# Attention and FFN kernel: transposes behind the maxima, statistics a batch ahead, maxima sent before denominators

### What is the reference?

```python
def attn(x):                      # x: 8 batches of 512 rows, 512 wide, float32; 32 heads of 16
    q, k, v = (split_heads(x @ W + b) for W, b in ((Wq, bq), (Wk, bk), (Wv, bv)))
    probs = softmax(einsum('bhqd,bhkd->bhqk', q, k) / sqrt(16))
    return merge_heads(einsum('bhqk,bhkd->bhqd', probs, v)) @ Wo + bo

def ffn(x):                       # weights rounded to float8_e4m3fn, then scaled by channel
    gate = silu(x @ q8(gate_w) * gate_scale)
    up = x @ q8(up_w) * up_scale
    return (gate * up) @ q8(down_w) * down_scale

x = x + layernorm(attn(layernorm(x)))
x = x + layernorm(ffn(layernorm(x)))
```

### What was edited?

The next batch's row transposes (items "x") move from the start of their step to its end, behind the step's four maxima, on TensorE, ScalarE and VectorE alike. Row statistics on VectorE are taken in steps 24 to 30 for the batch after the next; the first turn also keeps statistics in steps 2 to 5 for batch 1. POOL's moments follow in step 0 of the next turn, and ScalarE's normalisations in steps 5, 6, 7 and 13 (first turn: 7, 9, 13, 15). In step 5 POOL splits the keys before it rounds a weight block. On the SyncE queue the copies of the maxima in steps 5, 13, 21 and 29 stand before the copies of the denominators, as they already did in the last turn.

```diff
--- before.py
+++ after.py
@@ -292,9 +292,10 @@
 
     MAXIMA = NH * T
     XT_AT = (11, 12, 14, 16)
-    X_NORM_AT = (8, 9, 13, 15)
+    X_NORM_AT = ((7, 9, 13, 15), (5, 6, 7, 13))
     Y_STATS_AT = (8, 16, 18, 19)
-    X_STATS_AT = (2, 3, 4, 5)
+    X_STATS_AT = (24, 27, 28, 30)
+    FIRST_STATS_AT = (2, 3, 4, 5)
     OTOTAL = 12
     BIAS_AT = (11, 12, 13, 14)
     O_LOW_AT = (7, 9, 15, 17)
@@ -320,7 +321,7 @@
             if b + later < B:
                 out.append((("t", g), b + later))
         if n in XT_AT and b < B - 1:
-            out.insert(0, (("x", XT_AT.index(n)), b + 1))
+            out.append((("x", XT_AT.index(n)), b + 1))
         if n >= STEPS - T and b == B - 1:
             out.append((("f", n - STEPS + T), b))
         return out
@@ -551,8 +552,6 @@
                         if b * STEPS + n:
                             sp.wait_ge(st_full, GH * (b * STEPS + n))
                         fill(b + later, g)
-                if n % 8 == 5 and not last:
-                    denominators_even(b * O + n // 8)
                 if n % 8 == 1 and b * O + n // 8 and not (last and n > 1):
                     contexts_together(b * O + n // 8 - 1)
                 if n % T == 1:
@@ -561,7 +560,7 @@
                         max_rows(b + later, g)
                 if n % 8 == 1 and last and n > 1:
                     contexts_together(b * O + n // 8 - 1)
-                if n % 8 == 5 and last:
+                if n % 8 == 5:
                     denominators_even(b * O + n // 8)
                 if n == 6 and b:
                     load_residual(b, 0)
@@ -724,16 +723,18 @@
         def turn(b, last):
             for n in range(STEPS):
                 before = side_end(b, n - 1)
+                if n == 5 and before:
+                    parts(before[1], before[0])
                 j = job_at(ROUND_AT, b, n)
                 if j is not None:
                     weight_round(j)
-                if before and before[0][0] in "qk":
+                if n != 5 and before and before[0][0] in "qk":
                     parts(before[1], before[0])
                 if n == 2 and b:
                     times_reciprocal(b * O - 1, O - 1)
                 if n == 3 and b:
                     normalise(b * O - 1, O - 1, None)
-                if n == 6 and not last:
+                if n == (0 if b else 6) and not last:
                     moments("in", b + 1)
                     inverse_std("in", b + 1)
                 if n == (12 if last else 10):
@@ -887,8 +888,6 @@
             for n in range(STEPS):
                 g, c = divmod(n, T)
                 before = side_end(b, n - 1)
-                if n in XT_AT and not last:
-                    turned_high(b + 1, XT_AT.index(n))
                 if before:
                     side_high(before[1], before[0], side_at[before])
                 inverted = {2: b * O - 1, 12 if last else 10: b * O, 20: b * O + 1, 28 if last else 26: b * O + 2}.get(n, -1)
@@ -904,12 +903,14 @@
                         refine(refined, refined % O)
                     if j == 3 and turned >= 0:
                         invert_back(turned)
+                if n in XT_AT and not last:
+                    turned_high(b + 1, XT_AT.index(n))
                 if n % 8 == 0 and b * O + n // 8:
                     contexts_odd(b * O + n // 8 - 1)
                 if n % 8 == 4:
                     contexts_even(b, n // 8)
-                if n in X_NORM_AT and not last:
-                    normalise("in", x_rows, xn_ready, b + 1, X_NORM_AT.index(n))
+                if n in X_NORM_AT[b > 0] and not last:
+                    normalise("in", x_rows, xn_ready, b + 1, X_NORM_AT[b > 0].index(n))
                 if 22 <= n < 22 + T and b:
                     normalise("out", y, yn_ready, b - 1, n - 22)
                 if last and n >= STEPS - T:
@@ -1111,10 +1112,15 @@
                         t = Y_STATS_AT.index(n)
                         dve.wait_ge(side_free, side_at[("o", t), b] + 1)
                         stats("out", y, t)
-                    if n in X_STATS_AT and not last:
+                    if b == 0 and n in FIRST_STATS_AT:
+                        t = FIRST_STATS_AT.index(n)
+                        if t == 0:
+                            dve.wait_ge(x_in, 2 * 16)
+                        stats("in", x_rows, t)
+                    if b + 2 < B and n in X_STATS_AT:
                         t = X_STATS_AT.index(n)
                         if t == 0:
-                            dve.wait_ge(x_in, (b + 2) * 16)
+                            dve.wait_ge(x_in, (b + 3) * 16)
                         stats("in", x_rows, t)
                 if last and n >= STEPS - DOWN_PARTS:
                     part, i = ffn.F // DOWN_PARTS, n - STEPS + DOWN_PARTS
@@ -1305,9 +1311,6 @@
 
                 items = rot_step(b, n)
                 what, i, lo, hi, later = side_step(b, n)
-                if items and items[0][0][0] == "x":
-                    rot_item(items[0][1], items[0][0])
-                    items = items[1:]
                 beside = GH if len(items) >= GH else 0
 
                 for u in range(2):
@@ -1317,12 +1320,12 @@
                             rot_item(items[j][1], items[j][0])
                     if u == 0 and b * STEPS + n:
                         contexts(*divmod(b * STEPS + n - 1, STEPS))
+                for item, of in items[beside:]:
+                    rot_item(of, item)
                 for c in range(lo, hi):
                     side_piece(side_at[(what, i), later], later, (what, i), c)
                 if b == 0 and n in BIAS_AT:
                     bias_out(BIAS_AT.index(n))
-                for item, of in items[beside:]:
-                    rot_item(of, item)
 
         for b in range(0, B - 1):
             turn(b, False)
```

### What did one profiled run look like?

How to read it: one execution, slowest core, us unless ns; L and a number is a source line. 1 busy time by engine, 2 the same in 40 slices (tenths; PEclk the granted TensorE clock), 3 DMA queues, 4 the chain that set the end, 5 groups by cost and what they waited for, 6 DMA issues and landing times.

```text
span 1540.6 us, 23407 instructions
## 1 busy us (share of the span) xinstructions
PE 1474.7 (96%) x8304; PEld 565.9 (37%) x8304; DVE 1020.3 (66%) x1817; ACT 905.8 (59%) x1642; POOL 788.7 (51%) x783
## 2 busy tenths in 40 slices
PE   5999999999999999999999999899999999999995
PEld 2222222222222222222222222255555555555553
DVE  5888878778888788788788788542543525345243
ACT  5577778877877877877877877822222222222221
POOL 3364756776676675676776743543323323233232
PEclk9999999999999999999999999999999999999998
DMA  6233233333333332332332325402011110102010
GB/s 170 71 78 89 53 89 86 94 83 90 93 90 84 95 91 82 97 87 78 104 80 63 97 68 157 122 22 96 28 55 62 49 55 28 56 29 84 25 55 28
DMA packets 95532, 118.00 MB, mean 77 GB/s; under 512 B 23988, under 2 KB 54708, under 8 KB 95412
## 3 DMA queue, kind: packets, MB, share of 16 engines
q1 hardware_dynamic: 95416, 116.51, 26.7%
HBM read 52.45 MB, written 21.50 MB: 48 GB/s over the span
## 4 chain that ended last, share of the span: by engine, by line
PE 84%; DVE 5%; ACT 4%; DMA 2%; issue 2%; SPq 2%; POOL 1%; DVEq 0%; ACTq 0%; POOLq 0%
PE ring L1585 22%; PE side L1156 18%; PE contexts L1240 14%; PE down_sums L1599 11%; PE scores L1224 10%; PE maxima_scores L1201 6%; DVE maxima L1004 2%; ACT probs L900 2%; DMA q_stack<-max_parts 1%; PE maxima_scores L1209 1%; PE ring L1567 1%; PE down_sums L1156 1%; ACT x_rows L833 1%; DMA probs<-in_L_attn_Wq 0%; SPq L479 0%
## 5 line engine op out<-in xcount | busy, mean ns | idle before, releaser
L1004 DVE TENSOR_REDUCE maxima<-maxima_scores 128x1 f32<-128x512 f32 x1024 | 652.1, 681 | 121.0 <-PE maxima_scores L1201 116.1
L900 ACT ACTIVATE probs<-scores 128x512 f32<-128x512 f32 x1024 | 553.2, 600 | 161.2 <-PE scores L1224 157.5
L1224 PE MATMUL scores<-q_stack,k_stack 64*128 64x512 f16 x1024 | 314.1, 382 | 16.0 <-DMA q_stack<-max_parts 12.1
L1435 POOL TENSOR_TENSOR fuse_low<-fuse,fuse_high 128x512 fp32r<-128x512 f32 x96 | 137.8, 1436 | 360.4 <-ACT fuse_high L1463 360.4
L1201 PE MATMUL maxima_scores<-k_stack,q_stack 64*128 64x512 f16 x1024 | 315.2, 383 | 4.8 <-DMA k_stack<-qkT 2.6
L1240 PE MATMUL contexts<-probs,v_around_ones 128*32 128x512 f32 x2048 | 272.7, 604 | 3.8 <-ACT ctx_raw L840 1.7
L1525 DVE SCALAR_TENSOR_TENSOR fuse<-ring,up_scale,gate 128x512 f32<-128x512 f32 x96 | 72.0, 750 | 302.2 <-PE ring L1585 289.6
L1463 ACT CAST fuse_high<-fuse 128x512 fp32r<-128x512 f32 x96 | 59.4, 619 | 258.7 <-PE down_sums L1599 234.9
L1224 PEld LDWEIGHTS scores<-q_stack,k_stack 64*128 64x128 f16 x1024 | 61.5, 94 | 332.7 <-ACT probs L900 245.7
L1599 PE MATMUL down_sums<-down_q,fuse_high 128*128 128x512 f32 x380 | 164.7, 433 | 0.0
L1599 PE MATMUL down_sums<-down_q,fuse_low 128*128 128x512 f32 x380 | 148.9, 392 | 0.0
(11 more groups left out here) (228 smaller groups left out, 2173.4 us busy)
## 6 DMA issues: line engine op xcount, KB each, us to landing
q_stack<-qkT SPq DMA_DIRECT2D x192, 64.0 KB, 2.0
k_stack<-qkT SPq DMA_DIRECT2D x192, 64.0 KB, 2.0
x_rows<-in_L_attn_hidden_states SPq DMA_DIRECT2D x8, 1024.0 KB, 5.4
x_residual<-in_L_attn_hidden_states SPq DMA_DIRECT2D x32, 256.0 KB, 3.0
middle_rows<-y SPq DMA_DIRECT2D x32, 256.0 KB, 3.3
x_rows_ffn<-middle_rows SPq DMA_DIRECT2D x8, 1024.0 KB, 5.6
x_residual_ffn<-middle_rows SPq DMA_DIRECT2D x8, 1024.0 KB, 7.8
out_rows<-y_ffn SPq DMA_DIRECT2D x32, 256.0 KB, 2.2
```

What stands on the lines that cost most here:

```text
L900: act.activation(probs[:, n % 2, j, :], work[(b * (GH * STEPS) + GH * n + j) % RING][:], ACT.Exp, scale=float(D) ** -0.5).then_inc(p_full, 1)
L1004: dve.tensor_reduce(maxima[:, g % 2, at:at + 1], bank[:], AX.X, ALU.max).then_inc(rot_free, 1)
L1224: mm = pe.matmul(work[i % RING][:], k_st[half, s, c * P:c * P + P], q_st[half, s, :], start=True, stop=True)
L1435: pool.tensor_tensor(fuse_l[:, f % 2, :], fuse[:, f % 2, :], fuse_h[:, f % 2, :].bitcast(F32), ALU.subtract).then_inc(fl, 1)
```

### What were the times without the change?

| | before |
|---|---|
| median of 3 runs | 1544.12 us (1543.81 to 1544.7) |
| profiled execution: its own time, its span | 1542.6 us, 1540.6 us |
| TensorE matmul busy | 1474.7 us (96%) |
| VectorE busy | 1020.3 us (66%) |
| ScalarE busy | 905.8 us (59%) |
| GpSimd (POOL) busy | 788.7 us (51%) |
| granted TensorE clock, mean | 0.996 |

### What was predicted before the run?

TensorE, busy 117.67 of 120 us, was taken as the bound, with only its idle time to win: 12.1 + 4 - 1.5 = about 15 us, from 1544.1 to 1529.5 us; 1525 to 1538 in 8 of 10 cases.

### Faster or slower?

The changed kernel takes 1523.6 us (median of 4 runs, 1522.94 to 1524.29); the kernel before took 1544.41 us beside it. The profiled execution took 1523.99 us with a span of 1522.0 us, against 1542.6 and 1540.6 us before.

What follows compares the result with a forecast made beforehand.

Steps and rivals of the forecast that it cites:

- the 12.1 us of waits for the turned maxima: Query stack: TensorE's 11 waits of score matmuls, all 12.1 us taken as gone with maxima copied before denominators.
- The earlier key part: Key split ahead of the rounding: said to let the key stack's copies go earlier still in the queue; no separate size.
- the waits for normalised rows: Row transposes waiting for ScalarE, 4.1 us in 12 cases; 4 us taken as gone through earlier normalisation and later transposes.
- The allowance of 1 to 2 us for new waits: ScalarE gets a normalisation in step 5, behind its even-context copy; 1 to 2 us of new short waits over all batches.
- The way to a slower kernel: Transposed block holds its bank against next step's maxima: 0.7 us for each of 28 blocks, 20 us more, 1549 us; unlikely.

### Why was the prediction wrong?

The direction was right; a sum of 14.6 us was forecast and 20.8 measured. The sum got part of its size from one wrong term, and one effect was left out. A turn below is the work of one batch, 32 steps on TensorE, and the length of a step is its mean over turns 1 to 6.

**The main causes of the gain are two.** The SyncE queue's chain of copies starts 1.5 to 2.0 us earlier in each of turns 1 to 6, because POOL in step 5 splits the keys before it rounds a weight block; alone this took the kernel from 1544.64 to 1535.77 us, 8.9 us. And the transposed blocks stand behind the four maxima of their step; alone this took it from 1544.16 to 1535.68 us, 8.5 us. The order of maxima and denominators in the queue is worth about 2 us more once the other parts are in place. What the earlier statistics add within the whole change was not measured; step 9, which shortens only in the kernels that have them, gives 0.22 us a turn.

**Wrong: that the queue order is what frees the 12.1 us of waits for the turned maxima.** With the maxima ahead of the denominators as the only change, the kernel took 1545.26 us against 1544.16, nothing won. The wait went (step 7 from 5.11 to 3.49 us) and came back four steps later (step 11 from 4.44 to 6.89). The copies form one unbroken chain, at whose end ScalarE's logarithm of the denominators waits (18.5 us in all, 4.8 before), and behind it, in order, stand the exponentials for which TensorE waits. The earlier key part, which removes this, had half a sentence and no price in the prediction. With the queue order alone put back in the changed kernel the time was 1525.4 us for 1523.6. So the 12 us term came near the 11 us that the two parts give, for the wrong reason, which is luck.

**Left out: the maxima matmul that ran without a partner.** The prediction said that nothing but TensorE's idle time was to be won, and that a transposed block ahead of or behind the maxima gives the same sequence. Neither holds. A block ahead of the four maxima made VectorE reach the first maximum late, and the fourth, which needs its bank, started 0.32 us behind the score matmul that it is meant to run beside, in four steps a turn, with no wait in the profile. TensorE's busy time fell by 5.9 us at equal instructions. This is 1.3 us a turn, about 8 us over turns 1 to 6, for which the sum had nothing. The 8.5 us of the transposes moved alone hold it together with the waits for normalised rows, less about 1 us a turn that other steps lost.

**Mis-sized: the waits for normalised rows.** The 4.1 us of idle time in 12 waits went as forecast, but each wait of 0.35 us had lengthened its step by 0.53 us, 6.4 us in all. Earlier statistics and normalisation alone gave 6.4 us too (1537.75 for 1544.16, with an interval of 5.6 to 11.0), though some of it is step 9, and steps 7 and 11 gave some back.

**The allowance of 1 to 2 us for new waits was too small.** The changed kernel shows 4.2 us for transposes of the maxima that now come before VectorE is done, and 4.5 us for exponentials, 1.2 before. The first is the price of standing ahead of the side job: with the transposes behind it, the same wait was 0.3 us.

**The way to a slower kernel**, forecast at 20 us for a transposed block that holds its bank while the next step's maxima ask for it, exists and was avoided by the place of the block. In the changed kernel 1.3 us of side job follow each block and hide it. With the transposes behind the side job instead, the kernel lost 11.0 us of its gain: 1.3 us a turn in two steps whose fourth maximum came late, and 0.8 us by late copies of the context bank. The prediction called it unlikely because the sequence after a block is unchanged, which is not why it stayed away. It had also read the edit wrongly and took the transposes to stand at the very end of the step.

### What carries over to other kernels?

When an in-order queue issues its copies back to back, follow the chain to its last consumer before pricing a swap: here the swap moved a wait and only an earlier start of the chain won time. Fewer copies should too, which no run here shows. On an engine that is 97% busy, compare the lengths of like steps, not the listed idle time: a step of 3.80 us among steps of 3.47 us, with no wait in it, is where a matmul lost its partner. Where one ring serves two kinds of work, put the block with the long way back behind the short ones and ahead of work that needs no bank of the ring.

### What did the runs show of the hardware?

Two matmuls on different halves of the rows started within 0.01 us of each other, and a matmul that missed its partner cost 0.32 to 0.33 us more, while the profile called TensorE busy all the time. A wait of 0.35 us cost 0.53 us, the rest of it lost overlap of successive matmuls. Issues of the SyncE queue took 0.4 to 0.6 us each, for copies of 4 KB as for those of 256 KB, so that a chain of 24 copies took 14.6 us from the first to the last.
